# A delta-rule block with routed experts: grouped inversions, a folded output product, expert outputs picked out of PSUM banks, keys copied in halves

**Profile.** The page is one execution under the profiler, slowest core; times in us unless marked ns, Lnnn a source line. Parts: engine busy times, 40 slices in busy tenths (PEclk is TensorE's granted clock), DMA queues, the critical chain, the costliest instruction groups (busy, mean ns, idle before and its releaser), DMA issues.

```text
span 292.4 us, 5160 instructions
## 1 busy us (share of the span) xinstructions
PE 211.9 (72%) x1322; PEld 144.0 (49%) x1322; DVE 207.7 (71%) x743; ACT 153.3 (52%) x466; POOL 104.4 (36%) x167
## 2 busy tenths in 40 slices
PE   0787778520007999999997362989798989897990
PEld 0575666320006888778773231726264544644440
DVE  5598997589992355555543425398989899998785
ACT  2478789730024555555531224375758685766851
POOL 6004455660000000000000503057676766867485
PEclk9999799985555899999999875799999999999997
DMA  4964354532002122222120100000110202010111
GB/s 122 253 218 181 145 218 181 216 124 91 0 1 108 38 111 108 86 98 97 55 99 2 37 36 0 0 1 28 47 37 35 72 2 72 0 36 2 36 36 36
DMA packets 18741, 22.39 MB, mean 77 GB/s; under 512 B 2329, under 2 KB 12577, under 8 KB 18721
## 3 DMA queue, kind: packets, MB, share of 16 engines
q1 hardware_dynamic: 18720, 22.16, 21.3%
HBM read 3.28 MB, written 2.10 MB: 18 GB/s over the span
## 4 chain that ended last, share of the span: by engine, by line
PE 37%; DVE 36%; ACT 10%; issue 9%; DMA 3%; POOL 1%; DVEq 1%; ACTq 0%; SPq 0%
PE ps L1019 7%; DVE st L680 5%; PE ps L1166 5%; PE ps L1025 5%; DVE xi L791 4%; PE ps L1159 4%; DVE prod L784 3%; PE ps L1236 3%; PE ps L1142 3%; DVE xi L951 2%; DVE mv L687 2%; DVE xnT L898 2%; DVE lt L943 2%; ACT sq L464 2%; PE ps L1252 2%
## 5 line engine op out<-in xcount | busy, mean ns | idle before, releaser
L1259 PE MATMUL ps<-ewT,tt 128*128 128x512 f32 x128 | 59.1, 599 | 1.6 <-DVE lt L943 1.4
L631 ACT ACTIVATE gd_all<-ps,oh 128x128 f32<-128x128 f32 x128 | 36.0, 367 | 18.2 <-PE ps L1259 15.7
L414 POOL TENSOR_TENSOR h_all<-h_all,cb 128x512 f32<-128x512 f32 (+1 forms) x8 | 10.2, 1269 | 96.5 <-DVE cb L871 96.5
L1259 PEld LDWEIGHTS ps<-ewT,tt 128*128 128x128 f32 x128 | 22.5, 190 | 27.3 <-issue 17.6
L951 DVE TENSOR_TENSOR xi<-lt,gd_all 128x512 f32<-128x512 f32 x32 | 25.3, 792 | 6.1 <-DVE lt L943 2.8
L230 POOL TENSOR_TENSOR xi<-xi 128x256 f32<-128x256 f32 x31 | 22.5, 724 | 16.0 <-DVE xi L951 16.0
L550 ACT COPY tt<-dT_all 32x128 f32<-32x128 f32 (+1 forms) x32 | 13.0, 408 | 23.9 <-DVE dT_all L796 23.3
L1092 PE MATMUL ps<-tt,gs 32*32 32x32 f32 x128 | 5.0, 203 | 28.1 <-ACT tt L550 27.5
L378 POOL COPY gd_all<-gg 32x128 f32 (+1 forms) x28 | 11.9, 424 | 32.1 <-ACT gg L482 29.1
L824 DVE TENSOR_TENSOR sm<-ps,sm 128x256 f32<-128x256 f32 x32 | 13.0, 421 | 12.9 <-PE ps L1166 12.4
L1037 PE MATMUL ps<-wkvl,xnT 128*128 128x257 f32 x64 | 20.3, 471 | 2.3 <-DVE lr_all L720 1.1
(11 more groups left out here) (127 smaller groups left out, 495.4 us busy)
## 6 DMA issues: line engine op xcount, KB each, us to landing
kv_all<-kv SPq DMA_DIRECT2D x8, 512.0 KB, 3.1
kvs<-kv_all SPq DMA_DIRECT2D x8, 512.0 KB, 2.9
x_all<-in_L_attn_x_dram SPq DMA_DIRECT2D x8, 256.0 KB, 4.8
xnT_all<-xnT SPq DMA_DIRECT2D x8, 256.0 KB, 2.4
g_all<-gg SPq DMA_DIRECT2D x8, 256.0 KB, 2.3
gs<-g_all SPq DMA_DIRECT2D x8, 256.0 KB, 2.3
xns<-xnT_all SPq DMA_DIRECT2D x8, 256.0 KB, 2.4
out_dram<-x_all SPq DMA_DIRECT2D x8, 256.0 KB, 2.3
```

The lines of the kernel that those rows point to most:

```text
L631: last = nc.scalar.activation(ea[b][:, e], ps[:, 4 + 2 * b, e * F:e * F + F], ACT.Copy, scale=oh[s][:, n, e:e + 1])
L1259: nc.tensor.matmul(ps[:, bank, :], zT[s][:, n], ewT[:, EH * half:EH * half + EH, :].rearrange("p e f -> p (e f)"), start=True, stop=True). ...
```

**Starting point.**

- median of 3 executions: 296.0 us (294.42 to 301.91)
- profiled execution: its time, its span: 294.4 us, 292.4 us
- busy over the span: PE 211.9 us (72%), DVE 207.7 (71%), ACT 153.3 (52%), POOL 104.4 (36%)
- 66 to 88 us, the inversion: DVE busy 21.56 us, PE 0.84, ACT 1.82, granted clock 0.50
- 110 to 125 us, the recurrence: PE 14.76 us, DVE 8.10, ACT 8.24, granted clock 1.00
- 150 to 185 us, recurrence to pass 3: PE 19.16 us, DVE 12.65, ACT 10.23, granted clock 0.77
- 196 to 240 us, pass 3: PE 39.39 us, DVE 40.29, ACT 30.67, POOL 31.22

**Computes.**

```python
def delta(x, gates_w, gates_b, lr_w, lr_b, out_w, out_b):
    q, k, v = split(x @ gates_w + gates_b, 3)
    lr = x @ lr_w + lr_b
    k = k / norm(k)
    A = tril(k @ k.T, k=-1) + eye(T)             # 1024 x 1024 for each sequence
    u = solve_triangular(A, v, lower=True)
    score = einsum('nsk,ntk->nst', q, k)         # no mask
    y = einsum('nst,ntv->nsv', score, lr * u)
    return y @ out_w + out_b

# first layer
h = layernorm(x)
h = h + delta(layernorm(h, dn_g, dn_b), ...)
h = h + relu(layernorm(h, mn_g, mn_b) @ w1 + b1) @ w2 + b2
x = x + h
# second layer
z = layernorm(x)
chosen = argmax(z @ gate_w.T)                    # one of 8 experts
x = x + z + z @ expert_w[chosen].T
```

**Patch.** Nearly the whole kernel is written anew.

- Pass 1 makes the keys already transposed, with the weights as the stationary operand and width 512. They are not normalised; the norms come from the diagonal of the Gram matrix and are worked into the inverse. ScalarE copies the keys of the first four tiles out of PSUM in two halves. Values and rates are a product of their own, issued behind pass 1.
- The blocks are inverted in two groups of four tiles. One block row lies on two lanes, each with every second column, so each of the 31 steps works on half as many elements in a lane. Between the steps of the second group DVE does its part of the recurrence for tiles 1 and 2.
- Keys, values, Gram matrices and inverses of all tiles stay where they are written; the copies to and from a store are gone.
- The recurrence multiplies the state into the keys first, subtracts that from the values, and multiplies by the inverse once.
- The layer norm's mean and its scale are folded into the weights of the output product, the gate and the experts. Pass 3 multiplies the transposed x itself by them, with the gate's 8 columns beside the first expert.
- The masks and sums are replaced by conditional copies out of PSUM: ScalarE copies the first expert for a pair of sequences, and DVE copies each of the other 7 over it where the token chose that one. ScalarE scales what was picked and POOL adds it.
- The inputs are ordered anew, the products of tiles 0 to 6 with the folded matrix are issued at the start of pass 3, and 10 matmuls whose result nobody reads stand at the kernel's start.

The core of the diff (the functions removed are in the listing above):

```diff
+            def kT_(t):
+                pe.wait_ge(xnT_ready, t + 1)
+                earlier(pe, kT_ready, NS * t)
+                nc.tensor.matmul(ps[:, 1, :], gall[:, C:2 * C], rows(xnT_all[:, t]), start=True, stop=True).then_inc(kT_mm, 1)
+            def v_(t, of=ALL):
+                b = 4 if t == T - 1 else 2 * (t % 2)
+                earlier(pe, v_ready, t - 1)
+                for n in of:
+                    last = nc.tensor.matmul(ps[:, b + n // 2, VW * (n % 2):VW * (n % 2) + VW], xnT_all[:, t, n], wvc[:],
+                                            start=True, stop=True)
+                if NS - 1 in of:
+                    last.then_inc(v_mm, 1)
...
+            def kT_(t):
+                act.wait_ge(kT_mm, t + 1)
+                for of in (LOW, HIGH) if t < TG else (ALL,):
+                    nc.scalar.activation(rows(kT_all[:, t, span(of)]), rows(tiles(1)[:, span(of)]), ACT.Identity,
+                                         bias=kb).then_inc(kT_ready, len(of))
...
-            for j in range(Q - 1):
-                m, w = Q - 1 - j, j + 1
...
+        def parts(j):
+            m, w = Q - 1 - j, j // 2 + 1
+            top = m if m * w < Q else (m + 1) // 2
+            return [(half, lo, hi) for half, lo, hi in ((0, j + 1, j + 1 + top), (1, j + 1 + top, Q)) if hi > lo]
...
+            def eliminate(g, start, stop):
+                done = ELIM * g + 4 + sum(2 * len(parts(j)) for j in range(start))
+                sub_at = [done, done]
+                for j in range(start, stop):
+                    w, halves = j // 2 + 1, parts(j)
+                    mul_at, mul = [0, 0], {}
+                    for half, lo, hi in halves:
+                        mul[half] = prod[:, half, 0:(hi - lo) * w].rearrange("p (i k) -> p i k", k=w)
+                        dve.wait_ge(elim, sub_at[half])
+                        nc.vector.tensor_tensor(mul[half], lts[:, j, lo:hi].unsqueeze(2).broadcast_to([P, hi - lo, w]),
+                                                xi[g][:, j, 0:w].unsqueeze(1).broadcast_to([P, hi - lo, w]),
+                                                ALU.mult).then_inc(elim, 1)
+                        done += 1
+                        mul_at[half] = done
+                    for half, lo, hi in halves:
+                        dve.wait_ge(elim, mul_at[half])
+                        nc.vector.tensor_tensor(xi[g][:, lo:hi, 0:w], xi[g][:, lo:hi, 0:w], mul[half],
+                                                ALU.subtract).then_inc(elim, 1)
+                        done += 1
+                        sub_at[half] = done
+                    sub_at[1] = max(sub_at)
...
+            prepare(0)
+            eliminate(0, 0, 14)
+            norms(0)
+            eliminate(0, 14, Q - 1)
+            plain_(0)
+            turned(0)
+            prepare(1)
+            nc.vector.tensor_scalar(ab[:, :, 0], mv[:, 0, :, :, 1], EPS, None, ALU.add).then_inc(first_ab, 1)
+            eliminate(1, 0, 15)
+            dve.wait_ge(first_sd, 1)
+            nc.vector.reciprocal(rr[:, :, 0], sd[:, :, 0]).then_inc(first_rr, 1)
+            dve.wait_ge(nk_done, 1)
+            dve.wait_ge(v_ready, T)
+            rv_all(1)
+            eliminate(1, 15, 25)
+            rv_all(2)
+            eliminate(1, 25, Q - 1)
+            plain_(1)
+            turned(1)
+            rv_all(3)
...
-            def u_(i, s, n):
-                if n == 0:
-                    pe.wait_ge(wT_ready, 2 * i + s + 1)
-                if n >= 2:
-                    pe.wait_ge(u_ready[n - 2], 2 * i + s + 1)
-                earlier(pe, sm_ready[n], 2 * i + s + (1 if n == 0 else 0))
-                nc.tensor.matmul(tiles(3 + n % 2)[:, n], wT[s][:, n], sm[:, n, 0:C], start=False, stop=True,
-                                 skip_group_check=True).then_inc(u_mm[n], 1)
-            def sm_(i, s, n):
-                pe.wait_ge(lru_ready[n], 2 * i + s + 1)
-                if n >= 2:
-                    pe.wait_ge(sm_ready[n - 2], 2 * i + s + (2 if n == 2 else 1))
-                nc.tensor.matmul(ps[:, 6 + n % 2, 0:2 * C], kvs[s][:, n, 0:C], uu[:, n], start=True,
-                                 stop=True).then_inc(sm_mm[n][s], 1)
+            def ks(t, n):
+                pe.wait_ge(s_ready, 2 * (t - 1) + n // 2 + 1)
+                nc.tensor.matmul(ps[:, n, 0:C], kT_all[:, t, n], sm[:, n], start=True, stop=True).then_inc(ks_mm, 1)
+            def w_(t, n):
+                pe.wait_ge(rv_ready, t * NS + n + 1)
+                if n == 0:
+                    joined(pe, t12_ready, t + 1)
+                nc.tensor.matmul(ps[:, n, C:2 * C], tt_all[:, t, n], rv[:, n], start=True, stop=True).then_inc(w_mm, 1)
+            def s_(t, n, of=slice(0, 2 * C)):
+                if of.stop == C:
+                    pe.wait_ge(w_ready, t * NS + n + 1)
+                elif t == T - 1 and n in HIGH:
+                    pe.wait_ge(lrw_last, n - 1)
+                else:
+                    pe.wait_ge(lrw_ready, t * NS + n + 1)
+                last = nc.tensor.matmul(both(n)[:, of], k_all[:, t, n], ww[t % 2][:, n, of],
+                                        start=t == 0 and n % 2 == 0 and of.start == 0, stop=True, skip_group_check=True)
+                if of.start == 0 and n % 2 == 1:
+                    last.then_inc(s_mm, 1)
+                elif t == T - 1 and n % 2 == 1:
+                    last.then_inc(m_mm, 1)
...
+            def rv_(t, n):
+                at = t % TG * NS + n
+                dve.wait_ge(ks_mm, (t - 1) * NS + n + 1)
+                nc.vector.scalar_tensor_tensor(rv[:, n], v_all[:, t, n, 0:C], nk[t // TG][:, at:at + 1], ps[:, n, 0:C],
+                                               ALU.mult, ALU.subtract).then_inc(rv_ready, 1)
...
-            def join(i, s, n):
-                b, k = n % 2, 4 * i + 2 * s + n // 2
-                dve.wait_ge(ed_done[b], k + 1)
-                dve.wait_ge(ea_done[b], k + 1)
-                earlier(dve, add_step[b], ADDS * k)
-                nc.vector.tensor_tensor(es[b], ed[b], ea[b], ALU.add).then_inc(sum_done[b], 1)
...
+            def experts(t, pair, *which):
+                i = 2 * t + pair
+                pe.wait_ge(x1T_ready, NS * t + 2 * pair + 2)
+                for j in which:
+                    earlier(pe, picked, (E - 1) * (i - 1) + min(max(1, 2 * j), E - 1))
+                    for n in range(2):
+                        last = nc.tensor.matmul(part(j)[:, n], x1T[t % 2][:, 2 * pair + n], ewC[:, COLS[j]], start=True, stop=True)
+                    last.then_inc(ex_mm, 1)
...
+            def default(t, pair):
+                i = 2 * t + pair
+                act.wait_ge(ex_mm, len(COLS) * i + 2)
+                earlier(act, added, t - 1)
+                nc.scalar.copy(sel[t % 2][:, 2 * pair:2 * pair + 2], expert(0)).then_inc(default_set, 1)
+            def scale(t, of=ALL):
+                act.wait_ge(picked, (E - 1) * (2 * t + of[-1] // 2 + 1))
+                act.wait_ge(xrr_done, t + 1)
+                for n in of:
+                    last = nc.scalar.mul(sel[t % 2][:, n], sel[t % 2][:, n], rr2[:, 1, t, n:n + 1])
+                last.then_inc(scaled, 1)
...
+            def choose(t, pair):
+                i = 2 * t + pair
+                of = slice(2 * pair, 2 * pair + 2)
+                scores = part(0)[:, :, 0:E]
+                dve.wait_ge(ex_mm, len(COLS) * i + 1)
+                nc.vector.tensor_reduce(mx[t % 2][:, of], scores, AX_X, ALU.max).then_inc(max_done, 1)
+                dve.wait_ge(max_done, i + 1)
+                nc.vector.tensor_tensor(mask[t % 2][:, of], scores, mx[t % 2][:, of].unsqueeze(2).broadcast_to([P, 2, E]),
+                                        ALU.is_equal).then_inc(mask_ready, 1)
+            def pick(t, pair, j):
+                e, i = j + 1, 2 * t + pair
+                n = slice(2 * pair, 2 * pair + 2)
+                if j == 0:
+                    dve.wait_ge(mask_ready, i + 1)
+                    dve.wait_ge(default_set, i + 1)
+                else:
+                    dve.wait_ge(picked, (E - 1) * i + j)
+                dve.wait_ge(ex_mm, len(COLS) * i + (PLACE[e] + 1) // 2 + 1)
+                nc.vector.copy_predicated(
+                    sel[t % 2][:, n], mask[t % 2][:, n, E - 1 - e].unsqueeze(2).broadcast_to([P, 2, F]),
+                    expert(e)).then_inc(picked, 1)
```

More of the change, by code:

```diff
@@ L174, in delta_block_kernel @@
[L174 to L180, removed]
@@ L192, in delta_block_kernel @@
         block = ctx.enter_context(nc.Block())
         def earlier(eng, semaphore, value):
[L196 removed]
+            if value > 0:
                 eng.wait_ge(semaphore, value)
[L199 to L216 removed]
@@ new lines, in _ @@
+            pool.wait_ge(h_dve, 4)
+            xb2_(0)
+            xb2_(1)
+            pool.wait_ge(h_dve, 6)
+            xb2_(2)
+            xb2_(3)
+            pool.wait_ge(hnb_done, 2)
+            xb_(0, LOW)
+            pool.wait_ge(hnb_done, NS)
```

(338 more changed lines are left out.)

1730 lines of the change are left out of this document (781 added, 949 removed).

**Outcome.** New time over old: 0.6546, so faster.

The new kernel takes 193.76 us (median of 10, 192.97 to 194.74); the kernel before took 296.57 us beside it. The ratio is 0.6546, with a 95% interval of 0.6524 to 0.6568. The profiled execution took 193.22 us, and its span is 191.2 us. The prediction, 225 us with a range of 208 to 240, was right about the direction and 31 us too high.

What follows compares the result with a forecast made beforehand. The prediction took DVE's two inversions as the path: they end near 79 us, the recurrence near 114, the fold near 120, first pick near 136; pass 3's 88 us ends the span at 224, time near 225 us, range 208 to 240.

Steps and rivals of the forecast that it cites:

- the largest gain is work laid under the inversions: Inversions: pass 1's second half and three tiles of recurrence run beneath them; a larger gain than ending some 8 us earlier.
- the chain that was summed: Front: inversion starts at 29 us, two groups of about 24 end near 79, five tiles at 6.8 end near 114.
- The estimate of one elimination operation's length: Inversion on DVE: an elimination operation costs about 146 ns plus 1.07 ns an element in a lane.
- The chain made of it: Elimination of one group on DVE: halving the elements takes the chain from 22.5 us to about 19.
- fold and start-up, 22 us predicted: Between recurrence and pass 3: recurrence ends near 114 us, fold near 120, 16 us of start-up, first pick near 136.
- pass 3, 88 us predicted: Pass 3: a tile takes about 11 us instead of 13.3; eight tiles and the tail take 88 us.
- A pick was put at about 0.40 us: Pass 3 on DVE: fourteen picks of 256 elements cost 5.6 to 6.5 us a tile, no gain over 5.9.
- The way to slower that was named: Picks of 0.8 us (+45 us), recurrence not hidden under the second inversion (+30 us): 300 us; chance of slower 0.01.

**Why the prediction was wrong by 31 us.**

**The main cause of the gain.** The time fell from 296.6 to 193.8 us chiefly because PE, the matrix engine, no longer stands idle: 80.5 us of idle PE became 11.9. With nothing changed but the order, that is with all of pass 1 ahead of both inversions and the recurrence behind them, the new kernel took 231.4 us (one execution), 37.6 more. This is the largest single piece. The rest, 65 us (62.9 of the spans), is read from the traces, with no run for each part; nor has any run its own measure of the keys made transposed, the new form of the recurrence, the norms folded into weights, or the 10 matmuls at the start whose result nobody reads. Against that run with the stages in a row, the fold of the kernel before starts 21.5 us later (155.7 against 134.2), its fold and start-up of pass 3 take 19.3 us more (36.7 against 17.4), and its pass 3 takes 22.1 us more (100.0 against 77.9).

**Right: the largest gain is work laid under the inversions.** The prediction said so, and said why: PE and ACT idled from 60 to 87 us before (PE busy 0.46 of 27 us). With DVE's eight subtractions of tiles 1 and 2 moved behind the second inversion, PE idled 9.3 us at one point and the time rose by 10.8 us.

**Wrong, and the step that failed: the chain that was summed.** The prediction added up DVE's inversions, a start at 29 us and twice 24 us, to 79 (its terms give 77), and put five tiles of recurrence at 6.8 us behind them, to 114. That gave 18.2 us too much, since the fold starts at 95.8; of the 32.8 us by which the span of 224 us was too long, fold and start-up make 4.6 and pass 3 makes 10.0. Term by term: the first inversion began at 21.3 us, the two took 21.8 and 24 us and were over at 67.0 (12.0 us of the miss), and from there to the fold it was 28.8 us instead of 34 or 35 (the other 6.2), tiles following each other every 6.3 us.

The size of these terms is not all of it. What failed is that the inversions were taken as the path. With the second group's elimination left out, 14.6 us of DVE's busy time, the kernel took 192.9 us, and without the first group's, 14.8 us, it took 193.5 us with the fold at 95.6. PE was busy for 89.8 of the first 96 us, and that sum, not DVE's, is the one to make first. That PE's work and not a chain of waits through it sets the 95.8 us is likely, since from 67 to 96 us PE waited 0.2 us for another engine, but no run shows it.

The estimate of one elimination operation's length, 146 ns plus 1.07 ns an element, was good: it gives 210 ns at 60 elements, and 212 ns were measured. The chain made of it was not: put at 19 us, it took 15.7 (25.5 to 41.2 us). By the kernels' own loops the two operations of each step work on 5,200 elements in a lane fewer over the chain, which at 1.07 ns takes 5.6 us off the 22.5, to 16.9; and in the 22.5 stood one operation of 2.24 us whose like took 0.22.

**Wrong: fold and start-up, 22 us predicted, 17.5 measured.** In the kernel before, PE was busy 21.3 of the 36 us from 156 to 192 at a mean granted clock of 0.76; after, 13.4 of the 14 us from 96 to 110 at 1.00. The prediction's step here was a start-up of 16 us, for which it gave no working. In the trace after, the first tile goes in pairs of sequences, and the products with the folded matrix fill the gaps between its links. No run separates the two.

**Half right: pass 3, 88 us predicted, 78 measured.** A pick is a conditional copy of one expert's output for a pair of sequences. That picks bring DVE nothing over masks and joins was right: 6.2 against 5.9 us of DVE a tile. That the gain lies in the smaller choice, one normalisation less and the residual additions was right as well, for DVE's busy time fell from 12.2 us a tile (40.29 us in 44, at 13.3 us a tile) to 9.2 (46.99 us in 52, at 10.13). The prediction put a tile at 11 us and counted eight whole ones, where it is 10.13 us and the last tiles have less to do. That is 7 us of the 10. A pick was put at about 0.40 us by the slope of the elimination, which gives 0.42 at 256 elements, and took 0.44.

**A theory that fell on the way.** The trace after shows PE busy for 51.8 of the 52 us from 130 to 182, which looks like the bound of pass 3. With the expert matmuls cut to little over half their columns, 42.1 us busy instead of 61.0, a tile still took 10.14 us. With the picks halved it took 9.63 us, with the same matmuls busy for all of 52 us. DVE sets the pace, and PE's busy time is stretched to fill it. The Trainium skill says as much of the measure in Perfetto Trace Analysis, in its opening note: matmul busy time is a bad metric of how close a kernel is to its limit, because matmuls are pipelined. The two runs agree on the measure; the reason they don't test.

**The way to slower that was named** needed picks of 0.8 us each, and a recurrence that isn't hidden under the second inversion. Neither came: a pick took 0.44 us, and the matmuls of tiles 0 to 2 ran beneath the inversion.

**What to carry to other kernels.**

Where a stage leaves the matmul engine idle, first list what that engine has still to do and doesn't depend on the stage, and sum its own work: in this kernel, once the hole was filled, taking 15 us off the other engine's chain brought less than 1 us. Small operations of another engine that the matmuls wait for belong between the steps of its long chain; eight operations of 0.34 us behind the chain cost 10.8 us. And before calling an engine the bound because it is busy 99% of a stretch, shrink its work: here 31% less of its expert work left the pace as it was.

**What was not expected of the hardware.**

- The busy time of PE stretched to what was there: 51.8 of 52 us busy at 10.13 us a tile, and 52.0 of 52 at 9.63 us a tile with the same matmuls.
- PE's idle time costs twice. With the stages in a row again, the matmuls behind 26.5 us of idle ran at a granted clock of 0.50 (1.2 GHz), and the whole kernel's matmuls were busy 6.9 us longer. With DVE's eight subtractions moved, the 9.3 us hole was followed by eight matmuls of 128 columns in 2.08 us instead of 1.16. The Trainium skill, TensorE: Matmul & The Clock Gate, in its part on the clock gate, says that the clock is full or half by how busy the engine has recently been; these rows agree.
- A conditional copy of 256 elements a lane out of PSUM with a broadcast mask took 444 ns, one of 128 elements 300 ns: 1.1 ns an element, close to the 1.07 of the elimination's plain operations, and about 156 ns fixed.
